# Graph network on one core: the repeat flag moves into the attention stage, and the first two node blocks hand their gather rows on earlier

## The chip, the cores and the metric

The kernel runs on one core of one Trainium2 chip. The metric is the device time of one execution in microseconds (us), as the median of several runs. TensorE is PE in the rows, VectorE is DVE, ScalarE is ACT, GpSimd is POOL, and SyncE is SP; a small q behind a name is that engine's queue of issued transfers.

## The reference, cut to what matters

Four graph layers follow one another over 3125 nodes of 128 features and 50000 edges; each one's result is added to its input and normalized. The second layer is the one that the change touches:

```
h   = (x @ W).reshape(N, 4, 32)                  # 4 heads of 32 channels
e   = leaky_relu(a_i . h[row] + a_j . h[col])    # per edge (and one self loop per node) and head
keep, for each node and head, the 8 greatest e   # repeated edges count one by one
alpha = softmax of the kept e over the node's edges
out = elu(sum over kept edges of alpha * h[col]) # 128 features per node
x   = layernorm(x + out)
```

## The kernel before, in words

The kernel is a row of stages. Each opens a block with a program for every engine, and at its end the semaphores are cleared and all engines meet at a barrier. The second graph convolution (`phase_conv2`) writes the tables `heads`, `score`, `aj` and `xn` to HBM. Then comes a small stage, `phase_many`, then `phase_attention`, then the first gated stage, `phase_gru0`.

`phase_many` answers one question with one bit: does any node have so many repeated edges that counting them by the short way is not exact? VectorE takes two maxima over the tile `more` and joins them (L1251, L1252, L1254), TensorE transposes the column of 128 (L504), VectorE copies it out of PSUM, reduces it and compares (L496, L498, L500), and SyncE stores the flag to the HBM word `many` (L508) and waits for it to land. The attention stage's VectorE loads that word into a register (`flagged`) and tests it once per block, in `weights`.

`phase_attention` goes over the nodes in 25 blocks of 128 (`KB`), and in each block over 4 heads.

- ScalarE makes the mask `none` of a block from the adjacency (`no_edges`, L1458), 128x3136.
- TensorE makes the scores of one head in 7 chunks of 448 columns: one product of `none` with `identb`, which puts -1e30 where there is no edge, and one of `ajp` with `pick`, which adds the score of the sending node (L1412, L1413). Two PSUM buffers take turns.
- ScalarE moves each chunk to SBUF (`evacuate`, L1451) and adds the node's own score behind them from the tile `score` (L1452). Even heads lie in `S0`, odd heads in a part of `g_parts`.
- VectorE finds the 8 greatest values (`greatest`, L1539) and their places (`places`, L1545), each a scan of 3137 columns.
- VectorE turns places into rows of the table `heads` (`row_numbers`, five small operations, L1562 to L1570), 16 columns, that is two heads or one half, at a time.
- GpSimd issues one indirect transfer per column (`gather`, L1365), 32 per block and 800 in all, into the one buffer `G`.
- VectorE computes the softmax weights (`weights`, `shares`), multiplies and sums each half of `G` (`combine`, L1652, L1655), adds the residual and normalizes; the result is split into three bf16 parts, and TensorE adds it to the sums of the next stage.

VectorE's order is written out by hand in `tile(i, before, old)`: the scans of block i, with the rest of block i-1 (`before`) and i-2 (`old`) placed between them. The lines that matter here:

```
greatest(i, 1)
...
places(i, 1)
if before is None:
    row_numbers(i, 0)
...
greatest(i, 2)
if before is not None:
    combine(before, 0)
    row_numbers(i, 0)
```

`combine(before, 1)` and `row_numbers(i, 1)` stand behind `places(i, 3)`, and `weights(i)` ends the tile. GpSimd may begin a half when the half's rows are there (`rowr0`, `rowr1`) and `combine` of the block before has emptied that half of `G` (`aw0`, `aw1`). Gathers are numbered 0 to 799 below: block 0 has 0 to 31, block 1 has 32 to 63.

At the start of the stage, VectorE, TensorE and ScalarE each wait for all 14 constants that GpSimd makes (`cst`) and for all five loads of SyncE (`in_`: four slices of `ajp`, then `score`), whichever of them they read first. SyncE's queue issues these five and then a load of `xb`.

Of the kernel before, what the change touches and what calls it, by code (L numbers as in the profile page):

```python
# [1238 lines left out]
def phase_many(nc, d):  # L1239


    with ExitStack() as ctx:
        m = Mem(nc, ctx, "ma")
        eighth, first, most = (m.sb(n, [P, 1]) for n in ("eighth", "first", "most"))
        v = m.sem("steps")
        vector, tensor, sync = to_flag(nc, m, d, "many", most, 1)
        block = ctx.enter_context(nc.Block())

        @block.vector
        def _(dve):  # L1250
            nc.vector.tensor_reduce(eighth[:], d["more"][:, :, TOPK - 1], AX.X, ALU.max).then_inc(v, 1)  # L1251
            nc.vector.tensor_reduce(first[:], d["more"][:, :, 0], AX.X, ALU.max).then_inc(v, 1)  # L1252
            dve.wait_ge(v, 2)
            vector(dve, nc.vector.scalar_tensor_tensor(out=most[:], in0=first[:], scalar=-2047.0, in1=eighth[:],  # L1254
                                                       op0=ALU.add, op1=ALU.max))

        @block.tensor
        def _(pe):
            tensor(pe)

        @block.sync
        def _(sp):
            sync(sp)


# [15 lines left out]
def phase_attention(nc, d):  # L1281
# [8 lines left out]
    with ExitStack() as ctx:  # L1290
# [29 lines left out]
        stage = m.sb("stage", [P, 3, D], BF16)  # L1320
        s_ps = [m.ps(f"s_ps{i}", [P, 512]) for i in range(SIDES)]
        t_ps = m.ps("t_ps", [P, 512])
        names = ("acc", "cst", "past", "past_sp", "past_pool", "in_", "nmr", "smm", "sev", "mx", "mi", "v", "own_in", "t", "relr", "exr", "rowr0", "rowr1", "gath0", "gath1", "aw0", "aw1", "or_", "negr", "ex2r",
# [8 lines left out]
        def _(pool):  # L1332
            kw = dict(allow_small_or_imprecise_dtypes=True)
            c = q["cst"]
            nc.gpsimd.iota(own[:], [[P, KB]], base=0, channel_multiplier=1, **kw).then_inc(c, 1)
# [5 lines left out]
            nc.gpsimd.memset(one[:], 1.0).then_inc(c, 1)  # L1341
# [3 lines left out]
            pool.wait_ge(c, 10)  # L1345
# [6 lines left out]
            pool.wait_ge(c, 13)  # L1352
# [3 lines left out]
            pool.wait_ge(c, 14)  # L1356

            def gather(i):

                for half in range(2):  # L1360
                    pool.wait_ge(q[f"rowr{half}"], i + 1)
# [6 lines left out]
            with pool.Fori(0, KB) as i:  # L1368
                gather(i)

        @block.sync
        def _(sp):
            for h in range(HEADS):
                sp.dma_start(ajp[3 * h:3 * h + 3, :], d["aj"][:, h, :]).then_inc(q["in_"], 16)
# [66 lines left out]
        def _(act):  # L1441
            act.wait_ge(q["in_"], 16 * (HEADS + 1))
            act.wait_ge(q["cst"], 14)
# [64 lines left out]

            no_edges(0, False)
            evacuate(0, 0)  # L1510
# [16 lines left out]
        def _(dve):  # L1527
            dve.sem_inc(q["mi"], 2)
            dve.wait_ge(q["cst"], 14)
            nc.vector.tensor_scalar(own[:], own[:], float(N - 1), float(-OWN), ALU.min, ALU.add).then_inc(q["v"], 1)  # L1530
            dve.wait_ge(q["in_"], 16 * (HEADS + 1))
# [24 lines left out]
            def row_numbers(i, half):  # L1556
# [14 lines left out]
                                       op0=ALU.mult, op1=ALU.add).then_inc(q[f"rowr{half}"], 1)  # L1571

# [123 lines left out]
            def tile(i, before, old):  # L1696
# [6 lines left out]
                places(i, 0)  # L1703
                if before is not None:
                    shares(before, 1)
# [20 lines left out]
                places(i, 2)  # L1726
                if old is not None:
                    normalize(old, 1)
# [747 lines left out]
```

## Time and profile before

| | us |
|---|---|
| median of 3 runs | 2565.99 |
| runs | 2561.58 to 2566.32 |
| the profiled execution's own time | 2565.41 |
| its span in the trace | 2563.6 |
| PE busy | 2038.4 (80%) |
| DVE busy | 1691.2 (66%) |
| POOL busy | 799.1 (31%) |
| ACT busy | 771.3 (30%) |

Busy shares are means over stages that differ. The attention stage lies between about 902 and 1970 us of the span, and nearly all of POOL's busy time is in it. Times in the rows are from the span's start.

### The profile page before, as it was taken

Reading aid. Unit: us, or ns where it says so; the run is one execution under the profiler, and the core shown is the slowest. Engines: PE = TensorE matmul, PEld = TensorE weight load, DVE = VectorE, ACT = ScalarE, POOL = GpSimd, SP = SyncE. Lnnn points to the kernel's source line nnn. Section 1 sums busy time; section 2 is a strip of 40 time slices with the busy share of each in tenths; the row PEclk is TensorE's granted clock in tenths of the full one; section 3 lists DMA queues with packets and bytes.
Section 4 is the critical chain, followed back from the end, with each engine's and each line's share of the span. In section 5 each row is a group of like instructions: output and inputs, shape, how many; then the busy total and the mean of one; then the engine's idle time right before and its main releaser. Section 6 shows DMA issues by size and latency. Waiting matters only on the chain. (4 is left out here: it accounts for less than half of the span.)

```text
span 2563.6 us, 37867 instructions
## 1 busy us (share of the span) xinstructions
PE 2038.4 (80%) x7917; PEld 811.1 (32%) x7918; DVE 1691.2 (66%) x3424; ACT 771.3 (30%) x1532; POOL 799.1 (31%) x854
## 2 busy tenths in 40 slices
PE   4888877759889877878777787878772988998998
PEld 2333333324446511212111121212111444544454
DVE  5877777759955569989888898988881432431112
ACT  1011222220001155555555554555540111221000
POOL 3000000000000037777777777777773000000000
PEclk8999999979979955555555555555555999998999
DMA  2222222231222101111111111111113232221100
GB/s 84 80 77 77 74 73 72 73 89 44 69 67 66 55 10 16 17 20 20 16 20 16 20 16 20 18 18 20 16 20 83 83 105 73 72 83 32 60 27 25
DMA packets 198284, 123.51 MB, mean 48 GB/s; under 512 B 33688, under 2 KB 197658, under 8 KB 198248
## 3 DMA queue, kind: packets, MB, share of 16 engines
q1 hardware_dynamic: 164770, 106.66, 14.4%
q0 software_dynamic: 25600, 13.16, 3.8%
q10 hardware_dynamic: 7878, 3.22, 0.5%
q8 instruction: 20, 0.33, 0.0%
q14 instruction: 16, 0.13, 0.0%
HBM read 92.81 MB, written 30.14 MB: 48 GB/s over the span
## 5 line engine op out<-in xcount | busy, mean ns | idle before, releaser
L1365 POOL DMA_INDIRECT g_parts<-heads,at_rowno x800 | 767.7, 960 | 283.8 <-issue 254.8
L808 PE MATMUL g_agg<-g_AT,g_parts 128*128 (+1 forms) x2625 | 527.7, 362 | 40.6 <-PEq L873 31.6
L1412 PE MATMUL at_s_ps<-at_none,at_identb 128*128 128x448 bf16 x700 | 376.5, 538 | 225.7 <-ACT g_parts L1451 130.8
L1413 PE MATMUL at_s_ps<-at_ajp,at_pick 12*128 12x448 bf16 x700 | 374.1, 534 | 0.0
L808 PEld LDWEIGHTS g_agg<-g_AT,g_parts 128*128 128x128 bf16 x2625 | 260.4, 100 | 299.4 <-issue 39.5
L439 PE MATMUL bd_cnt_ps<-bd_hot_hd,bd_hot_lo 128*128 128x512 bf16 x542 | 207.4, 390 | 96.0 <-DVE bd_hot_hd L411 67.0
L411 DVE TENSOR_SCALAR bd_hot_hd<-bd_codes,bd_shifts,gi_places 128x800 bf16<-128x800 int16 x542 | 260.9, 481 | 0.0
L1451 ACT COPY at_S<-at_s_ps 128x448 f32<-128x448 f32 x350 | 181.5, 532 | 172.3 <-PE at_s_ps L1413 120.9
L1412 PEld LDWEIGHTS at_s_ps<-at_none,at_identb 128*128 128x128 bf16 x700 | 75.8, 108 | 477.2 <-ACT g_parts L1451 230.6
L410 DVE TENSOR_SCALAR bd_hot_lo<-bd_low,gi_lows 128x128 bf16<-128x128 int16 x542 | 135.9, 251 | 134.8 <-issue 90.6
L1451 ACT COPY g_parts<-at_s_ps 128x448 f32<-128x448 f32 x350 | 181.0, 531 | 129.1 <-PE at_s_ps L1413 122.1
L469 ACT ACTIVATE g_AT<-bd_cnt_ps 128x800 f32 x98 | 82.0, 837 | 400.6 <-PE bd_seg_ps L445 400.6
L1539 DVE MAX8 at_top<-at_S 128x8 f32<-128x3137 f32 x50 | 170.6, 3413 | 26.2 <-ACT g_parts L1451 14.2
L445 PE MATMUL bd_seg_ps<-bd_ring,bd_hot_d 128*32 x1084 | 172.0, 280 | 3.9 <-SPq L1044 2.5
L1539 DVE MAX8 at_top<-g_parts 128x8 f32<-128x3137 f32 x50 | 171.0, 3420 | 0.0
L1545 DVE FIND_INDEX8 at_idx<-at_top,g_parts 128x8 uint32<-128x3137 f32 x50 | 171.0, 3419 | 0.0
L1545 DVE FIND_INDEX8 at_idx<-at_top,at_S 128x8 uint32<-128x3137 f32 x50 | 170.9, 3419 | 0.0
L541 POOL IOTA re_codes<- 128x800 int16 x1 | 0.8, 804 | 501.7 <-ACTq L524 501.7
L440 PE MATMUL bd_cnt_ps<-bd_hot_hd,bd_hot_lo 128*128 128x288 bf16 x542 | 155.8, 288 | 0.0
L1413 PEld LDWEIGHTS at_s_ps<-at_ajp,at_pick 12*128 12x128 bf16 x700 | 68.2, 97 | 263.6 <-issue 263.6
L439 PEld LDWEIGHTS bd_cnt_ps<-bd_hot_hd,bd_hot_lo 128*128 128x128 bf16 x542 | 52.0, 96 | 241.7 <-DVE bd_hot_hd L411 237.4
L445 PEld LDWEIGHTS bd_seg_ps<-bd_ring,bd_hot_d 128*32 128x32 f32 x1084 | 95.6, 110 | 100.5 <-issue 98.2
(348 smaller groups left out, 2044.7 us busy)
## 6 DMA issues: line engine op xcount, KB each, us to landing
bd_ring<-in_edge_attr SPq DMA_DIRECT2D x271, 128.0 KB, 2.2
g_parts<-heads,at_rowno POOLq DMA_INDIRECT x800, 2.4
g_parts<-ptab SPq DMA_DIRECT2D x12, 672.0 KB, 5.8
ptab<-g_stage SPq DMA_DIRECT2D x14, 336.0 KB, 2.9
c_inv<-inv SPq DMA_DIRECT2D x14, 224.0 KB, 3.2
c_xT<-xT SPq DMA_DIRECT2D x14, 224.0 KB, 2.7
g_meT<-meT SPq DMA_DIRECT2D x14, 224.0 KB, 2.5
g_ind<-ind SPq DMA_DIRECT2D x14, 224.0 KB, 4.6
```

The lines of the kernel that those rows point to most:

```text
L410: nc.vector.tensor_scalar(hot_lo[:, j, :], low[:], lows[:, at], None, ALU.is_equal)
L411: nc.vector.tensor_scalar(hot_hd[:, j, :], codes[:], shifts[:, bass.ds(w, 1)], places[:, at], ALU.add, ALU.is_equal).then_inc(hots[j], 1)
L439: nc.tensor.matmul(cnt_ps[u][:, 0, :], left, hot_hd[:, j, 0:512], start=first, stop=True, skip_group_check=True)
L440: nc.tensor.matmul(cnt_ps[u][:, 1, 0:KB * WIN - 512], left, hot_hd[:, j, 512:], start=first, stop=True, skip_group_check=True).then_inc(co ...
L445: ins = nc.tensor.matmul(seg_ps[u][:, 0:D + 1], hot_d[:, j, :], attr, start=opens and j == 0, stop=True, skip_group_check=True)
L808: ins = nc.tensor.matmul(out, d["parts"][:, k, part, :], d["AT"][:, k, bass.ds(c * CH, CH)], start=(k == 0 and part == 0), stop=(k == KB - ...
L1365: nc.gpsimd.indirect_dma_start(G[:, k, :], None, heads, bass.IndirectOffsetOnAxis(ap=rowno[:, k:k + 1], axis=0)).then_inc(q[f"gath{half}"] ...
L1412: nc.tensor.matmul(s_ps[n % SIDES][:, 0:CH], identb[:], none[:, cols], start=True, stop=False)
L1413: nc.tensor.matmul(s_ps[n % SIDES][:, 0:CH], pick[:, h, :], ajp[:, cols], start=False, stop=True).then_inc(q["smm"], 1)
L1451: nc.scalar.copy(S[h % 2][:, c * CH:(c + 1) * CH], s_ps[n % SIDES][:, 0:CH]).then_inc(q["sev"], 1)
L1539: nc.vector.max(top[:, h * TOPK:(h + 1) * TOPK], S[h % 2][:] if h % 2 == 0 else S[1]).then_inc(q["mx"], 1)
L1545: nc.vector.max_index(idx[:, h * TOPK:(h + 1) * TOPK], top[:, h * TOPK:(h + 1) * TOPK], S[h % 2][:] if h % 2 == 0 else S[1]).then_inc(q["m ...
```

## The change

The stage `phase_many` is taken out. Its work is done at the head of `phase_attention`, by the same engines in the same order, but without the copy out of PSUM, and with the store of the flag behind the six loads in SyncE's queue. VectorE waits for the stored flag before it loads it. GpSimd makes the constant `one` first, with a semaphore of its own; ScalarE makes the first mask when that is there, and waits for the other constants and for `score` behind the mask; TensorE waits for the constants and `ajp`, no longer for `score`. In block 0 the rows are numbered for one head at a time (`first_rows`, the same five operations on 8 columns) and GpSimd's 32 gathers of that block are written out ahead of its loop, 8 behind each head. In block 1 `combine(0, 0)` and `row_numbers(1, 0)` move from behind `greatest(1, 2)` to ahead of it.

```diff
-            nc.gpsimd.memset(one[:], 1.0).then_inc(c, 1)
+            nc.gpsimd.memset(one[:], 1.0).then_inc(q["one_r"], 1)
-            with pool.Fori(0, KB) as i:
+            for h in range(HEADS):
+                pool.wait_ge(q["rowq"], h + 1)
+                for k in range(h * TOPK, (h + 1) * TOPK):
+                    nc.gpsimd.indirect_dma_start(G[:, k, :], None, heads, bass.IndirectOffsetOnAxis(
+                        ap=rowno[:, k:k + 1], axis=0)).then_inc(q[f"gath{h // 2}"], 16)
+            with pool.Fori(1, KB) as i:
                 gather(i)
...
             sp.dma_start(xb[:], d["xn"][0:P, :]).then_inc(q["x_in"], 16)
+            sp.wait_ge(q["flag_r"], 1)
+            sp.dma_start(d["many"], flag[:]).then_inc(q["flag_out"], 16)
...
-            pe.wait_ge(q["cst"], 14)
-            pe.wait_ge(q["in_"], 16 * (HEADS + 1))
+            pe.wait_ge(q["most"], 1)
+            nc.tensor.transpose(t_ps[0:1, 0:P], xt[:, 2:3], d["ident"][:]).then_inc(q["most_turned"], 1)
+            pe.wait_ge(q["cst"], 13)
+            pe.wait_ge(q["aj_in"], 16 * HEADS)
...
-            act.wait_ge(q["in_"], 16 * (HEADS + 1))
-            act.wait_ge(q["cst"], 14)
+            act.wait_ge(q["one_r"], 1)
             no_edges(0, False)
+            act.wait_ge(q["cst"], 13)
+            act.wait_ge(q["in_"], 16)
             evacuate(0, 0)
...
-            dve.wait_ge(q["cst"], 14)
+            nc.vector.tensor_reduce(xt[:, 0:1], d["more"][:, :, TOPK - 1], AX.X, ALU.max).then_inc(q["most_v"], 1)
+            nc.vector.tensor_reduce(xt[:, 1:2], d["more"][:, :, 0], AX.X, ALU.max).then_inc(q["most_v"], 1)
+            dve.wait_ge(q["most_v"], 2)
+            nc.vector.scalar_tensor_tensor(out=xt[:, 2:3], in0=xt[:, 1:2], scalar=-2047.0, in1=xt[:, 0:1],
+                                           op0=ALU.add, op1=ALU.max).then_inc(q["most"], 1)
+            dve.wait_ge(q["most_turned"], 1)
+            nc.vector.tensor_reduce(rest[0:1, 0:1], t_ps[0:1, 0:P], AX.X, ALU.max).then_inc(q["most_v"], 1)
+            dve.wait_ge(q["most_v"], 3)
+            nc.vector.tensor_scalar(flag[:], rest[0:1, 0:1], 1.0, None, ALU.is_ge).then_inc(q["flag_r"], 1)
+            dve.wait_ge(q["cst"], 13)
             nc.vector.tensor_scalar(own[:], own[:], float(N - 1), float(-OWN), ALU.min, ALU.add).then_inc(q["v"], 1)
-            dve.wait_ge(q["in_"], 16 * (HEADS + 1))
+            dve.wait_ge(q["in_"], 16)
+            dve.wait_ge(q["flag_out"], 16)
             many = flagged(nc, dve, d, "many")
...
+            def first_rows(h):
+                V = nc.vector
+                part = slice(h * TOPK, (h + 1) * TOPK)
+                dve.wait_ge(q["mi"], h + 3)
+                V.tensor_copy(idxf[:, part], idx[:, part]).then_inc(q["rowq_v"], 1)
+                V.tensor_scalar(isown[:, part], idx[:, part], float(OWN), None, ALU.is_equal).then_inc(q["rowq_v"], 1)
+                V.tensor_copy(topc[:, part], top[:, part]).then_inc(q["rowq_v"], 1)
+                dve.wait_ge(q["rowq_v"], 4 * h + 3)
+                V.scalar_tensor_tensor(out=node[:, part], in0=isown[:, part], scalar=own[:, 0:1], in1=idxf[:, part],
+                                       op0=ALU.mult, op1=ALU.add).then_inc(q["rowq_v"], 1)
+                dve.wait_ge(q["rowq_v"], 4 * h + 4)
+                V.scalar_tensor_tensor(out=rowno[:, part], in0=node[:, part], scalar=float(HEADS), in1=headno[:, part],
+                                       op0=ALU.mult, op1=ALU.add).then_inc(q["rowq"], 1)
+                if h == HEADS - 1:
+                    dve.sem_inc(q["t"], 8)
...
                 places(i, 0)
+                if before is None:
+                    first_rows(0)
...
                 places(i, 1)
                 if before is None:
-                    row_numbers(i, 0)
+                    first_rows(1)
...
+                if second:
+                    combine(before, 0)
+                    row_numbers(i, 0)
                 greatest(i, 2)
-                if before is not None:
+                if before is not None and not second:
                     combine(before, 0)
                     row_numbers(i, 0)
...
             tile(0, None, None)
-            tile(1, 0, None)
+            tile(1, 0, None, True)
```

`first_rows(2)` stands behind `places(0, 2)` and `first_rows(3)` behind `places(0, 3)` in place of `row_numbers(0, 1)`.

## Rows read from the trace of the kernel before

**Rows 1.** The gathers' line: durations in ns (min/median/max), then waits before and behind.
```profile
L1365 POOL DMA_INDIRECT g_parts<-heads,at_rowno x800: 940/944/1464, 933.8 to 1956.3; - x160
  DVE at_rowno L1570: 29.0, 4
  DVE g_parts L1652: 116.7, 24
```

**Rows 2.** Timeline of POOL (start, us, engine line op): gathers 0, 31, 32, 64, 799.
```profile
933.84 1.12 POOL L1365 DMA_INDIRECT g_parts<-heads,at_rowno  x1 [28.04 <-DVE at_rowno L1570]
...
973.13 0.94 POOL L1365 DMA_INDIRECT g_parts<-heads,at_rowno  x1 [0.30 <-issue]
974.38 0.94 POOL L1365 DMA_INDIRECT g_parts<-heads,at_rowno  x1 [0.30 <-issue]
...
1014.73 0.94 POOL L1365 DMA_INDIRECT g_parts<-heads,at_rowno  x1 [0.30 <-issue]
...
1956.32 0.94 POOL L1365 DMA_INDIRECT g_parts<-heads,at_rowno  x1 [0.30 <-issue]
```

**Rows 3.** Timeline of DVE at the stage's end.
```profile
1959.16 0.69 DVE L1652 TENSOR_TENSOR g_parts<-g_parts,at_alpha 128x512 f32<-128x512 f32 x1 [20.30 <-DMA g_parts<-heads,at_rowno]
```

**Rows 4.** Timeline of several engines, from the flag's stage to the first evacuation.
```profile
898.88 0.20 DVE L1251 TENSOR_REDUCE ma_eighth<-gr_more 128x1 f32<-128x25 f32 x1 [1.72 <-PEq L60]
900.63 0.24 SPq L508 DMA_DIRECT2D many<-ma_flag  x1
902.50 1.21 SPq L1374 DMA_DIRECT2D at_ajp<-aj  x4
902.52 0.17 POOL L1335 IOTA at_own<- 128x25 f32 x1 [175.28 <-POOLq L60]
904.20 1.74 SPq L1376 DMA_DIRECT2D at_xb<-xn  x1
905.18 0.62 POOL L1353 TENSOR_SCALAR_AFFINE_SELECT at_pick<-at_pick 12x512 bf16<-12x512 bf16 x1
907.28 2.91 ACT L1458 ACTIVATE at_none<-g_AT,at_one 128x3136 bf16<-128x3136 bf16 x1 [11.88 <-DMA at_score<-score]
910.45 0.53 PE L1412 MATMUL at_s_ps<-at_none,at_identb 128*128 128x448 bf16 x1 [10.64 <-ACT at_none L1458]
911.50 0.53 ACT L1451 COPY at_S<-at_s_ps 128x448 f32<-128x448 f32 x1 [1.31 <-PE at_s_ps L1413]
```

**Rows 5.** Timeline of POOL around another flag's load, in an earlier stage.
```profile
542.60 0.80 POOL L541 IOTA re_codes<- 128x800 int16 x1 [501.68 <-ACTq L524]
...
546.76 2.75 POOL L739 IOTA rp_dest<- 128x3136 int16 x1 [2.51 <-POOLq L60]
```

**Rows 6.** Timeline of DVE, blocks 0 and 1 and the first half of block 2.
```profile
918.05 3.43 DVE L1539 MAX8 at_top<-at_S 128x8 f32<-128x3137 f32 x1 [12.04 <-ACT at_S L1452]
921.70 3.42 DVE L1545 FIND_INDEX8 at_idx<-at_top,at_S 128x8 uint32<-128x3137 f32 x1
...
932.12 0.17 DVE L1562 CAST at_idxf<-at_idx 128x16 f32<-128x16 uint32 x1
...
932.68 0.18 DVE L1570 SCALAR_TENSOR_TENSOR at_rowno<-at_node,at_headno 128x16 uint32<-128x16 f32 x1
...
950.08 3.43 DVE L1539 MAX8 at_top<-at_S 128x8 f32<-128x3137 f32 x1
...
964.26 3.42 DVE L1539 MAX8 at_top<-at_S 128x8 f32<-128x3137 f32 x1
967.60 0.67 DVE L1652 TENSOR_TENSOR g_parts<-g_parts,at_alpha 128x512 f32<-128x512 f32 x1
...
969.79 0.17 DVE L1570 SCALAR_TENSOR_TENSOR at_rowno<-at_node,at_headno 128x16 uint32<-128x16 f32 x1
...
986.07 3.43 DVE L1539 MAX8 at_top<-at_S 128x8 f32<-128x3137 f32 x1 [0.60 <-ACT g_parts L1451]
...
1006.19 0.17 DVE L1570 SCALAR_TENSOR_TENSOR at_rowno<-at_node,at_headno 128x16 uint32<-128x16 f32 x1
```

More of the change, by code:

```diff
@@ L1236, in _ @@
                     (products, turn, project), (3, 11, 19), prepare)
[L1239 to L1263, printed above, removed]
 EARLY = 5
@@ L1320, in phase_attention @@
         stage = m.sb("stage", [P, 3, D], BF16)
+        flag = m.sb("flag", [1, 1], I32)
         s_ps = [m.ps(f"s_ps{i}", [P, 512]) for i in range(SIDES)]
         t_ps = m.ps("t_ps", [P, 512])
-        names = ("acc", "cst", "past", "past_sp", "past_pool", "in_", "nmr", "smm", "sev", "mx", "mi", "v", "own_in", "t", "relr", "exr", "rowr0", "rowr1", "gath0", "gath1", "aw0", "aw1", "or_", "negr", "ex2r",
+        names = ("most", "most_turned", "most_v", "flag_r", "flag_out", "one_r", "aj_in", "rowq", "rowq_v", "acc", "cst", "past", "past_sp", "past_pool", "in_", "nmr", "smm", "sev", "mx", "mi", "v", "own_in", "t", "relr", "exr", "rowr0", "rowr1", "gath0", "gath1", "aw0", "aw1", "or_", "negr", "ex2r",
                  "x_in", "yr", "bn", "mvr", "sdr", "rsr", "xnr", "tr", "xtr", "hi", "r", "mid", "lo", "xt_out", "p_out")
@@ L1355, in _ @@
             heads = d["heads"].rearrange("n (h c) -> (n h) c", c=HC)
-            pool.wait_ge(c, 14)
+            pool.wait_ge(c, 13)
             def gather(i):
                 for half in range(2):
-                    pool.wait_ge(q[f"rowr{half}"], i + 1)
+                    pool.wait_ge(q[f"rowr{half}"], i)
                     pool.wait_ge(q[f"aw{half}"], i)
@@ L1373, in _ @@
             for h in range(HEADS):
-                sp.dma_start(ajp[3 * h:3 * h + 3, :], d["aj"][:, h, :]).then_inc(q["in_"], 16)
+                sp.dma_start(ajp[3 * h:3 * h + 3, :], d["aj"][:, h, :]).then_inc(q["aj_in"], 16)
             sp.dma_start(score[:], d["score"].rearrange("(i p) f -> p i f", p=P)).then_inc(q["in_"], 16)
             sp.dma_start(xb[:], d["xn"][0:P, :]).then_inc(q["x_in"], 16)
+            sp.wait_ge(q["flag_r"], 1)
+            sp.dma_start(d["many"], flag[:]).then_inc(q["flag_out"], 16)
             def store(i):
@@ L1694, in split_lo, with tile @@
                 nc.vector.tensor_tensor(stage[:, 2, :], rest[:], stage[:, 1, :], ALU.subtract).then_inc(q["lo"], 1)
-            def tile(i, before, old):
+            def tile(i, before, old, second=False):
                 greatest(i, 0)
@@ L1726, in tile @@
                 places(i, 2)
+                if before is None:
+                    first_rows(2)
                 if old is not None:
@@ L1734, in tile @@
                     split_lo(old)
-                if before is not None:
+                if before is None:
+                    first_rows(3)
+                else:
                     combine(before, 1)
-                row_numbers(i, 1)
+                    row_numbers(i, 1)
                 weights(i)
             tile(0, None, None)
-            tile(1, 0, None)
+            tile(1, 0, None, True)
             with dve.Fori(2, KB) as i:
@@ L2443, in make @@
                 phase_conv2(nc, d, w, repeats)
-            phase_many(nc, d)
             d["acc"] = carry.enter_context(nc.psum_tensor("acc", [P, 3, 512], F32))
```

4 lines of the change are left out of this document (2 added, 2 removed).

## The prediction, made before the changed kernel was run

> **What bounds the kernel now.** I read the page first, for the stage. POOL's busy time is nearly all on one line, the gathers, and its mean share of 31% hides that inside the attention stage it is hardly ever idle. So the second view is that line with its waits [rows 1]: in 800 gathers POOL waited for row numbers 4 times, 29.0 us in all, and 28.0 of these were ahead of gather 0 [rows 2]. VectorE, on the other hand, waited 24 times for gathered rows, 116.7 us in all [rows 1], and at the stage's end it stands 20.30 us until the last ones land [rows 3]. The reader is to see one unbroken string: from gather 0 at 933.84 to gather 799 at 1956.32, 1022.5 us over 799 steps, 1.28 us each. What follows the last gather (combine, normalize, the next stage's loads) hangs on it by a fixed distance. Hence the rule for this case: a change in the stage is worth what it moves gathers by, once POOL is no longer starved. Before gather 0 the chain is another: flag stage, barrier, loads, mask, scores, scan, row numbers [rows 4, 6].
>
> **Removing the flag's stage.** Its first VectorE operation starts at 898.88; the attention stage's first transfer goes out at 902.50 and its first constant starts at 902.52 [rows 4]. If the attention stage opens where the flag's did, all its engines begin 3.62 us earlier, about 898.88. The flag's own operations stay, less one copy; they run in VectorE's idle time ahead of its first scan (it waited 12.04 us for that scan's input [rows 6]).
>
> **The first mask and the first scores.** The loads and the constants keep their distances from the opening. `one` is ready at about 899.1, so the mask, 2.91 us long [rows 4], runs from about 899.2 to 902.1 instead of from 907.28, 4.78 us behind the opening. TensorE needs the mask, the constants (905.80 minus 902.52, so 3.28 behind the opening: 902.2) and `ajp`. The mask-to-product step was 910.45 minus the mask's end at 910.19, 0.26, so the first product starts at 902.4, unless `ajp` is late. Its landing is not shown. From above it is bounded by the moment at which all five loads were in, 4.78 behind the opening or 903.7, from below by the 1.21 us in which the four are issued, 900.1; I take 902.4 as not late, since `score` is issued last of the five. The first evacuation stood 1.05 behind the first product, so 903.45; but it now waits for `score` itself, 898.88 plus 4.78, that is 903.66. TensorE has meanwhile begun the second buffer, and the later chunks follow TensorE's pace, so I count the evacuation's chain as beginning between 903.45 and 903.66: 911.50 minus that is 7.84 to 8.05. With `ajp` only at 903.7 the first evacuation would be at 904.8, a gain of 6.7. I take **7.9**; the first scan moves from 918.05 to 910.15. Call this moment x; before it was 918.05.
>
> **The flag as a new wait.** VectorE now waits for the flag's store and loads it before the first scan; behind that wait stands everything VectorE does. The flag is computed by about 900.5, as before (before, its transfer went out at 900.63 [rows 4]), but in SyncE's queue it stands behind six loads. The last of them is issued from 904.20 for 1.74 us, that is to 3.44 behind the opening: 902.3. The old store was out at 900.63 and by 902.50 it had landed and the barrier was passed, 1.87 us, so the new one has landed by 904.2. A load of such a flag is not shown by itself; between the starts of two stages with only such loads and a branch between them lay 4.16 us [rows 5], barriers and four GpSimd constants included. That is the upper bound, and nothing the lower: VectorE is free between 904.2 and 908.4, ahead of x at 910.15 by 1.8 us at the least. Cost nothing; if the cover were gone, each microsecond later would cost one. The Trainium skill (DMA: Bandwidth & Descriptors, Latency and other measured facts) puts the floor of such a register load at about 0.6 us; by that VectorE would be ready at 904.8. No run here shows the load alone.
>
> **Row numbers head by head in block 0.** The five operations cost 932.86 minus 932.12, 0.74 us, for 16 columns [rows 6]; with 8 I take the same, since the operations are short either way (half of it from below). With the gap to the next scan I book 0.83 a group. Four groups take the place of two: tile 0 grows by 1.66 us. Head 0's places end at 925.12, x + 7.07; its rows are there at x + 7.8, and GpSimd, which stood 0.98 between row numbers (932.86) and gather 0 (933.84), starts at **x + 8.8**. Before it was x + 15.8. The other heads are numbered at about x + 15.6, 23.4 and 31.1, while their gathers come due at x + 18.9, 29 and 39: never late. The 32 gathers take 974.38 minus 933.84, 40.54 us [rows 2], so POOL could begin block 1 at x + 49.4.
>
> **Block 1's rows ahead of head 2.** Here it is starved. Tile 1 begins at 950.08, x + 32.03, and now at x + 33.69; its third scan began 14.18 us into the tile (964.26), and `combine` and the row numbers took from 967.60 to 969.96, 2.36. They now follow `places(1, 1)` at once, with some 0.14 for the step that `combine` waits for: rows at x + 33.69 + 14.18 + 0.14 + 2.36 = x + 50.4, gather 32 at **x + 51.35**, a pause of 2.0 us on POOL. Before it was 974.38, x + 56.33. So this pair of edits gives 4.98 us. Left behind `greatest(1, 2)` the rows would be 3.4 us later. The halves of G that `combine(0, 0)` needs are gathers 0 to 15, landed by about x + 30.
>
> **What comes due next.** Block 2: tile 2 began 35.99 us behind tile 1 and its first rows were there 20.29 us behind that (986.07, 1006.36) [rows 6]: now x + 33.69 + 36.1 + 20.3 = x + 90.1, and a GpSimd that had waited would start at x + 91.1. Gather 64 comes due 40.35 us behind gather 32 (1014.73 minus 974.38), at x + 91.7. That is a margin of only 0.6 us; in the kernel before it was over 8. I book nothing, with 1 us as the upper bound. From block 3 on VectorE, which has 116.7 us of waits over 24 blocks, 4.9 per block, gains on POOL again.
>
> **DVE against POOL.** Three of the four new groups run beside gathers. The longest gather of 800 took 1.46 us where the median is 0.94 [rows 1], so a group costs POOL at most 0.52, three 1.6, less than its pause of 2.0: nothing. The Trainium skill (SBUF — State Buffer, SBUF: two separate sides) speaks against this edit: a VectorE fp32 copy inside SBUF locks GpSimd out of writing descriptors until it is done, and an example there goes from 620 to about 3100 ns. By that figure three hits would be an estimated 7.4 us, 5.4 beyond the pause, and the sum below 7.5. The trace does not agree with such a size: none of the gathers, beside 50 groups with the same copy, was blocked by more than 0.52.
>
> **Sum.** 7.9 + 4.98 = 12.9 us, made against the profiled execution: 2565.41 - 12.9 = 2552.5. The median stands 0.58 above that execution, so 2553.1; I write **2553**. A measurement of this kernel can tell about 0.2%, 5.1 us, from no change; its own three runs lie 4.7 us apart.
>
> **The rivals.**
> - *Only the opening gains.* If VectorE's second tile is later than I have it (a score chunk or `combine` waits for something I don't see), gather 32 stays at x + 56 and the head-by-head edit ends in POOL's pause: 7.9, that is 2558. For it: the pause is real and each late microsecond of tile 1 or 2 goes straight through. Against it: all pieces of tile 1 are in the rows.
> - *The flag's wait replaces the wait removed.* If the tiny store waits its turn behind the 1.74 us load and lands 4 to 5 us later than booked, VectorE's first scan is at 913, and 3 us go: 2556. For it: the queue order. Against it: the 1.8 us of cover at the worst bound.
> - *Nothing is gained*, because something else than the gathers sets the stage's end, or what is gained returns later: 2566. Against it stand 20.30 us of waiting for the last gathers.
> - *The port.* If VectorE shut GpSimd out not only through a group's copy but through the scan behind it, 3.43 us [rows 6], three gathers of block 0 would lose 10.3 us, 8.3 beyond the pause: a gain of 4.6, 2561.4. The longest gather, 0.52 above the median, speaks against it. [...]
> - *Slower.* The 32 gathers of block 0 are now straight-line code that runs once. Were each a step dearer, because the instructions must be brought in afresh, block 0 would be longer. It decides from (12.9 + 2.0 + 5.1) / 31 = 0.65 us per gather, 1.9 us a step instead of 1.25; at 2.5 us a step 31 steps cost 38.8, less 2.0 of pause and 12.9 of gain: 2590. Against it: the loop's first pass was as fresh, and its 31 steps took 39.3 us [rows 2], 1.27 each.
>
> **Chances and range.** Forecast, a gain of 9 to 16 us: 0.80. Only the opening 0.05 and flag 0.03 (both faster too), port 0.01, nothing gained 0.07, slower 0.04. So faster 0.88, same 0.08, slower 0.04. The range: from below, no pause on POOL at block 1 (2.0 more), an opening of 8.05, and 2 us for the spread of runs: 2549. From above, `ajp` late (1.2), block 2 starved (1.0), half the port's bound (0.8), and 2 us of spread give 2558, and the likelier rivals lie at 2556 to 2558: 2559.
>
> **What would show it.** In the trace of the changed kernel: the first mask starts near 899.2 and the first evacuation near 903.6; the first scan near 910.2 with VectorE's wait ended by the evacuation and not by a transfer; gather 0 near 919.0; gather 32 near 961.5 behind a pause of about 2 us that row numbers end; gather 64 near 1001.9 with no pause; gather 799 near 1943.4; the same distance from there to the end. The prediction is wrong if the mask's wait is merely handed to `score` or the flag, if gathers of block 0 are dearer than 1.25 to 1.3 us a step, or if POOL waits again in blocks 2 or 3.

## The result, and the profile of the changed kernel

| | before | changed |
|---|---|---|
| median | 2566.12 us (6 runs, 2561.58 to 2569.16) | 2548.60 us (6 runs, 2546.64 to 2554.16) |
| ratio, 95% interval | | 0.9932 [0.9919, 0.9945] |
| profiled execution, its own time | 2565.41 | 2554.16 |
| its span | 2563.6 | 2552.5 |
| PE / DVE / POOL / ACT busy | 2038.4 / 1691.2 / 799.1 / 771.3 | 2030.5 / 1694.7 / 796.3 / 771.7 |

The change makes the kernel 17.4 us faster, with an interval from 14.1 to 20.8. The forecast was a gain of 12.9 us and a time of 2553, the range 2549 to 2559: the measured median lies 0.4 us below that range.

The rows of the changed kernel that answer to the earlier ones, first the gathers' lines (the 32 of block 0 now have one of their own, L1345; the columns are those of [rows 1]):

```profile
L1339 POOL DMA_INDIRECT g_parts<-heads,at_rowno x768: 938/944/1437, 964.8 to 1944.3; - x192
  DVE at_rowno L1564: 3.6, 3
  DVE g_parts L1663: 110.8, 23
...
L1345 POOL DMA_INDIRECT g_parts<-heads,at_rowno x32: 940/944/1119, 922.0 to 960.9; - x32
```

The timeline of the opening, to be laid beside [rows 4] and the first scan of [rows 6]:

```profile
901.15 1.23 SPq L1353 DMA_DIRECT2D at_ajp<-aj  x4
901.28 0.20 DVE L1513 TENSOR_REDUCE at_xt<-gr_more 128x1 f32<-128x25 f32 x1 [1.81 <-PEq L60]
901.28 2.91 ACT L1439 ACTIVATE at_none<-g_AT,at_one 128x3136 bf16<-128x3136 bf16 x1 [3.58 <-POOL at_one L1309]
904.77 0.28 SPq L1357 DMA_DIRECT2D many<-at_flag  x1
905.57 0.53 PE L1395 MATMUL at_s_ps<-at_none,at_identb 128*128 128x448 bf16 x1 [3.37 <-DMA at_ajp<-aj]
906.75 0.53 ACT L1432 COPY at_S<-at_s_ps 128x448 f32<-128x448 f32 x1 [2.57 <-PE at_s_ps L1396]
913.18 3.43 DVE L1533 MAX8 at_top<-at_S 128x8 f32<-128x3137 f32 x1 [8.52 <-ACT at_S L1433]
```

The reader is to see three things. The stage opens with the flag's first operation, as assumed (this execution reached that point 2.40 us later than the earlier one, 901.28 against 898.88, in code that did not change, so distances count and not times from the start). The first product waits for a transfer, `ajp`, and not for the mask. And the first scan is still ended by the last evacuation, not by the flag: the flag's wait is hidden.

The timeline of POOL, for gathers 0, 31, 32 and 799, beside [rows 2]:

```profile
922.01 1.12 POOL L1345 DMA_INDIRECT g_parts<-heads,at_rowno  x1 [17.57 <-DVE at_rowno L1579]
...
960.88 0.94 POOL L1345 DMA_INDIRECT g_parts<-heads,at_rowno  x1 [0.30 <-issue]
964.76 0.94 POOL L1339 DMA_INDIRECT g_parts<-heads,at_rowno  x1 [2.94 <-DVE at_rowno L1564]
...
1944.34 0.94 POOL L1339 DMA_INDIRECT g_parts<-heads,at_rowno  x1 [0.30 <-issue]
```

Gather 0 stands 8.83 us behind the first scan and gather 32 stands 51.58 behind it, where 8.8 and 51.35 were forecast; the pause at gather 32 is there, 2.94 - 0.30 = 2.6 us against 2.0 foreseen. From gather 0 to 31 it took 38.87 us, 0.4 less than in the kernel before. At the stage's end VectorE waits for the last gathers as it did before [rows 3]:

```profile
1947.19 0.69 DVE L1663 TENSOR_TENSOR g_parts<-g_parts,at_alpha 128x512 f32<-128x512 f32 x1 [20.30 <-DMA g_parts<-heads,at_rowno]
```

What was not foreseen lies between these marks.

### The profile page after: what moved, and what is told of

The parts are those of the page before. It is cut to its first block and busy times, and to the rows that moved or that the text cites. A ratio compares the mean times of both kernels' runs of the same rounds, so it can differ in the third digit from the quotient of the medians.

```text
span 2552.5 us, 37847 instructions
## 1 busy us (share of the span) xinstructions
PE 2030.5 (80%) x7917; PEld 809.5 (32%) x7918; DVE 1694.7 (66%) x3433; ACT 771.7 (30%) x1532; POOL 796.3 (31%) x854
## 3 DMA queue, kind: packets, MB, share of 16 engines
q1 hardware_dynamic: 164770, 106.66, 14.4%
## 5 line engine op out<-in xcount | busy, mean ns | idle before, releaser
L1339 POOL DMA_INDIRECT g_parts<-heads,at_rowno x768 | 734.6, 957 | 248.9 <-issue 245.3
L1533 DVE MAX8 at_top<-at_S 128x8 f32<-128x3137 f32 x50 | 170.6, 3413 | 17.4 <-ACT g_parts L1432 8.7
```

Source lines behind the costliest of these rows:

```text
L1339: nc.gpsimd.indirect_dma_start(G[:, k, :], None, heads, bass.IndirectOffsetOnAxis(ap=rowno[:, k:k + 1], axis=0)).then_inc(q[f"gath{half}"] ...
L1533: nc.vector.max(top[:, h * TOPK:(h + 1) * TOPK], S[h % 2][:] if h % 2 == 0 else S[1]).then_inc(q["mx"], 1)
```

## Where the time went: the stage cut into five stretches

From here on each trace is cut at the flag's first operation, the first scan, gathers 32, 64 and 799, and the next stage's first load (`g_inv`). The kernel before was traced three times and the changed one three times, so scatter between executions can be seen. "Rest of the kernel" is what follows the attention stage. Microseconds:

| trace | flag to scan | scan to 32 | 32 to 64 | 64 to 799 | 799 to next stage | sum | rest of the kernel |
|---|---|---|---|---|---|---|---|
| before | 19.17 | 56.33 | 40.35 | 941.59 | 15.01 | 1072.45 | 592.27 |
| before (e5) | 19.21 | 56.32 | 40.34 | 941.10 | 15.16 | 1072.13 | 590.52 |
| before (e12) | 19.38 | 56.32 | 40.34 | 941.28 | 15.05 | 1072.37 | 592.64 |
| changed | 11.90 | 51.58 | 40.14 | 939.44 | 14.97 | 1058.03 | 593.19 |
| changed (e1) | 11.10 | 51.56 | 40.12 | 937.61 | 14.52 | 1054.91 | 587.06 |
| changed (e13) | 11.83 | 51.57 | 40.13 | 940.08 | 14.72 | 1058.33 | 590.80 |

Against the mean of the three traces of the kernel before, the stage lost 14.0 to 17.4 us, 15.2 in the mean: 7.6 at the opening, 4.8 up to gather 32, 0.2 in block 1, 2.3 in gathers 64 to 799 and 0.3 at the end. Ahead of the stage nothing differs in the mean: the flag's first operation starts at 899.7 in the three traces before and at 899.6 in the three changed ones.

The rest of the kernel is the same code, and its length varies by 6 us from trace to trace. In e1 it took 5.2 us less than in the first trace of the kernel before. The two rows below are that stretch in the two traces, before and then e1 (length, then busy time and count of PE, PEld, DVE, ACT and POOL, the granted clock, DMA share, GB/s): the same instructions, and PE busy 4.9 us less, at a granted clock of 0.95 instead of 0.94.

```profile
1971.33:2563.60 592.27, 527.08 (x2389) 280.09 (x2389) 166.06 (x387) 77.68 (x121) 0.31 (x3) 0.94 0.23 68
```

```profile
1952.54:2539.60 587.06, 522.18 (x2389) 278.42 (x2389) 166.07 (x387) 77.69 (x121) 0.31 (x3) 0.95 0.23 68
```

A difference of 2 us between two medians can thus come from there; seventeen traces of thirteen programs have this stretch between 586.9 and 593.2.

## The experiments

All gains are against the kernel before on the same chip, in us, with the 95% interval, worked out from the ratio and its interval. e12 to e15 were run once each, for their traces, and have no gain.

| | kernel | gain | stage sum in its trace |
|---|---|---|---|
| e1 | changed, once more | 16.4 [13.1, 19.7] | 1054.91 |
| e2 | opening only | 13.6 [10.3, 16.9] | 1061.40 |
| e3 | row numbers only | 6.2 [3.6, 8.7] | 1064.81 |
| e4 | changed, block 1 not ahead | 14.4 [11.3, 17.4] | 1058.37 |
| e5 | before, against itself | -0.3 [-2.6, 2.1] | 1072.13 |
| e6 | flag inside, old waits | 5.4 [3.1, 7.7] | 1067.38 |
| e7 | changed, no pause | 16.9 [13.6, 20.5] | 1054.58 |
| e8 | changed, three small operations more on VectorE | 13.6 [10.0, 16.9] | 1060.71 |
| e9 | e7 with one load of ajp | 18.5 [14.9, 21.8] | 1054.44 |
| e10 | changed, product in two pieces | 13.3 [10.0, 16.9] | 1058.61 |
| e11 | before, one operation moved | -0.3 [-3.1, 2.3] | 1071.02 |
| e12, e13 | before and changed, traces | | 1072.37, 1058.33 |
| e14 | before, three small operations more | | 1071.43 |
| e15 | changed, twelve small operations more | | 1060.52 |

### The parts of the change

**e1, the changed kernel again.** No edit.

> The changed kernel once more, unedited. Theory A (the profile: the stage gives 14.4 us from its opening to the next stage's first load, and what the median of the first six runs showed beyond that is scatter of unchanged stages): 14 to 15 us below the kernel before. Theory B (unchanged stages run faster too, by some 3 us, in every execution): 17 to 18 us below. Both: the first product again waits for ajp, about 4.4 us behind the stage's opening.

It came out between the two theories, 16.4, with an interval that takes in both. In its trace the stage alone is 17.4 us shorter than the mean of the kernel before, but the traced execution was e1's fastest (2541.27 against a median of 2546.26), and the stage's mean gain over three traces is 15.2. So theory B isn't needed, and it isn't refuted: about 1 us of 16.4 and 2 of 17.4 lie outside what the stage shows. In this trace `ajp` landed earlier, and `score` is the one that ends ScalarE's wait, 4.94 us behind the opening (902.44 - 897.50), close to the 4.78 of the prediction:

```profile
897.50 1.24 SPq L1353 DMA_DIRECT2D at_ajp<-aj  x4
902.44 1.21 ACT L1432 COPY at_S<-at_s_ps 128x448 f32<-128x448 f32 x2 [1.90 <-DMA at_score<-score]
```

**e2, the opening alone, and e3, the row numbers alone.** In e2 `first_rows` and the reordering are undone; e3 is the kernel before with just these two.

```diff
...
-            tile(1, 0, None, True)
+            tile(1, 0, None)
```

> Only the opening: flag inside the stage and relaxed waits, row numbers by halves and block 1 in the old order. Theory A: first scan 12.0 us behind the opening as in the changed kernel (19.3 before), gather 0 then at 15.8 behind the first scan, 7.3 us below the kernel before. Theory B: 10 to 11 us below, if the three extra microseconds come with the stage taken out. A third theory, that the gathers run smoother since VectorE's operations meet them elsewhere (2.15 us in the changed kernel's profile from gather 64 to 799): then this depends on the edit, and gather 64 to 799 takes either 941.6 as before or about 939.4.

> Only the row numbers: block 0 head by head and block 1 ahead of head 2; the flag's stage and the old waits stay. Theory A: first scan as before (19.3 us behind the flag stage's opening), gather 0 at 8.8 behind it, gather 32 at 51.6 behind it instead of 56.3, so 4.8 us below the kernel before, up to 7 if the gathers also run smoother. Theory B: 5 as well.

In e2 the first scan stood 11.20 behind the flag's first operation (8.0 less than before) and gather 0 stood 15.81 behind the scan, the old distance. In e3 it was 19.20 and 8.83, and gather 32 at 51.96. So the two parts do just what they were said to do, and don't touch each other. But both also shortened gathers 64 to 799, to 938.62 and 938.57, though neither changes anything there. That is the first sign of a third term: it is had once, by either part. It isn't the stage taken out that brings it, since e3 keeps that stage. The gains point the same way (e2 and e3 19.8 together, e1 16.4), but their intervals are too wide to show it.

**e4, block 1's rows behind the third scan again.** The edit is the one line shown above and nothing else, in the changed kernel.

> The changed kernel with combine and row numbers of block 1 back behind the third scan. Gather 32 comes 3.4 us later (pause of 5.6 instead of 2.2 us on GpSimd), and the time is 3.4 us above the changed kernel, 11 below the kernel before by theory A, 14 by theory B. If the pause didn't matter the time would be that of the changed kernel.

Gather 32 stood 54.79 behind the scan, 3.2 later than in the changed kernel. The sum of the stage was 1058.37 against 1057.09 in the mean of the three, only 1.3 more, as this trace had a short opening (11.12) and short gathers (937.90). The time can't be told from that of e1. The step is shown in the trace; a gain in the time is not.

**e6, the flag inside and nothing else.** The changed kernel with the row numbers as in e2, and with the waits of TensorE and ScalarE put back; of ScalarE:

```diff
             act.wait_ge(q["one_r"], 1)
-            no_edges(0, False)
             act.wait_ge(q["cst"], 13)
+            act.wait_ge(q["aj_in"], 16 * HEADS)
             act.wait_ge(q["in_"], 16)
+            no_edges(0, False)
```

> The flag is worked out inside the stage, but ScalarE and TensorE wait for constants and all five loads as before, and the row numbers stay as before. By the sum of the prediction 3.6 us below the kernel before: the first scan 15.6 us behind the opening. If an extra comes with the removed stage itself (another code layout, 2 to 3 us on gathers 64 to 799), 6 to 7 us below.

The first scan stood 15.63 behind the flag: 3.6 us for the stage taken out, to the tenth, and so 4.4 of e2's 8.0 for the waits. Gathers 64 to 799 took 939.24 here.

### The third term: what VectorE is doing when a gather starts

A step from one gather to the next is 1.25 us in most of the 735 between 64 and 799. Seven are longer by 1.7 each (they come every 112 gathers, in every trace: 11.6 to 12.5 us in all). The others that are dear (more than 1.26 us) are counted here for each trace, with what they cost together beyond the common step:

| trace | dear steps | their cost, us | common step, us | 64 to 799 |
|---|---|---|---|---|
| before, e5, e12 | 61, 61, 55 | 11.9, 11.9, 11.8 | 1.248 | 941.6, 941.1, 941.3 |
| changed, e1, e13 | 35, 37, 35 | 9.7, 8.2, 10.3 | 1.248 | 939.4, 937.6, 940.1 |
| e2, e3, e4 | 40, 54, 38 | 9.3, 9.2, 8.7 | 1.248 | 938.6, 938.6, 937.9 |
| e6 | 41 | 8.3 | 1.251 | 939.2 |
| e7, e9 | 43, 40 | 9.4, 9.4 | 1.249 | 938.8, 939.1 |
| e8 (changed, three more) | 67 | 10.9 | 1.251 | 942.2 |
| e15 (changed, twelve more) | 41 | 11.8 | 1.249 | 941.9 |
| e14 (before, three more) | 39 | 9.2 | 1.248 | 938.9 |
| e11 (before, one moved) | 36 | 9.3 | 1.248 | 939.0 |
| e10 (changed, two pieces) | 71 | 10.4 | 1.248 | 940.4 |

The three traces of the kernel before agree within 0.5 us, and all three of the changed one lie below: the term belongs to the kernels. The cost is what counts and not the number of dear steps: e3 has 54 of them, nearly as many as the kernel before, and costs no more than e2.

A meeting is a gather that starts while VectorE is in the midst of certain operations. In the kernel before, gather 360 (number 8 of block 11, counted from 0; the expectations call it the eighth) starts while VectorE works on the first step of the residual, 128x128 from two tiles:

```profile
1394.45 0.28 DVE L1666 SCALAR_TENSOR_TENSOR g_parts<-g_parts 128x128 f32<-128x128 f32 x1
```

```profile
1394.51 1.05 POOL L1365 DMA_INDIRECT g_parts<-heads,at_rowno  x1 [0.30 <-issue]
1395.86 0.94 POOL L1365 DMA_INDIRECT g_parts<-heads,at_rowno  x1 [0.30 <-issue]
```

In the changed kernel, VectorE's turn from one looped tile to the next takes 0.39 us and not the 0.62 of the kernel before (e2 and e6 0.50, e3 0.52). The turn is the idle time ahead of a block's first scan. It isn't a wait for ScalarE, which the rows name: `S0`, which this scan reads, was filled over 2.8 us earlier in each block looked at, and in the changed kernel ScalarE's copy nearest to the scan ends only behind its start. Here it is in the kernel before and then in the changed one:

```profile
1391.01 3.43 DVE L1539 MAX8 at_top<-at_S 128x8 f32<-128x3137 f32 x1 [0.62 <-ACT g_parts L1451]
```

```profile
1380.29 3.43 DVE L1533 MAX8 at_top<-at_S 128x8 f32<-128x3137 f32 x1 [0.39 <-ACT g_parts L1432]
```

No line of that loop's head was changed; only the code around it. In the changed kernel the same operation is over by 1384.01, and gather 360 starts at 1383.98 and lasts 0.94:

```profile
1383.73 0.28 DVE L1677 SCALAR_TENSOR_TENSOR g_parts<-g_parts 128x128 f32<-128x128 f32 x1
```

```profile
1383.98 0.94 POOL L1339 DMA_INDIRECT g_parts<-heads,at_rowno  x1 [0.30 <-issue]
```

How long a gather is held can be read exactly. In all seventeen traces, of 380 gathers from number 64 on that started inside a 128x512 product, 360 were longer than the common 0.944 us by more than 0.01, and each by what was left of the product less 0.13 us; the first step of the residual follows the same line (0.22 to 0.23 left at 1394.51, 0.11 longer). Of 7593 that started inside a scan 28 were longer, and of 361 inside the 128x64 sum behind the product none. So busy time on VectorE as such holds nothing up.

The turn then explains the number 8 gathers. In most blocks the first step of the residual, 0.28 long, begins 0.05 us ahead of gather 8 in the kernel before, so 0.23 is left, and less 0.13 that makes 0.10 (measured 0.11); it begins 0.14 ahead in e3, which leaves 0.01 (measured 0.02), and 0.26 ahead in the changed kernel, which leaves nothing.

Summed from gather 64 on, the product's meetings cost 7.6 to 8.5 us in the kernel before and 7.6 to 9.3 in the changed one, the first residual step's 1.9 to 2.3 and then nothing, and those of the subtraction that fills `rest` 1.4 to 1.6 and then 0.3 to 0.6.

The Trainium skill (SBUF — State Buffer, Who interferes with whom) says that a VectorE operation with two inputs in SBUF and a GpSimd one that reads SBUF contend. These rows agree: the product, the residual's steps and the subtraction all have two inputs. They aren't the only ones here, as 29 of 403 gathers that started inside the one-input 128x128 `tensor_scalar` were longer too, by 0.05 in the mean. The prediction weighed only what more of VectorE's work could cost; that the kernel before already paid some 12 us in such meetings, and that a shift could give part of it back, is what it had not thought of.

**e8, e14, e15: VectorE later by a little in every looped tile.** Small memsets are put at the head of each; VectorE has waits to spare. From the product at a block's end to the next first scan it took 5.61 us in the changed kernel, 5.85 in e8 and 6.19 in e15, and 5.82 in the kernel before and 5.94 in e14.

```diff
             def tile(i, before, old, second=False):
+                if old is not None:
+                    for k in range(3):
+                        nc.vector.memset(nap[:, k:k + 1], 0.0)
                 greatest(i, 0)
```

> The changed kernel with three memsets of one element per partition on VectorE at the head of each looped tile, about 0.25 us in all; the result is the same. VectorE has 4 to 5 us of waits per block, so its work as such costs nothing. Theory C (which operations of VectorE a gather meets sets its length): the turn of the loop is again as long as in the kernel before (0.39 plus 0.25 against 0.62 us), the eighth gathers are dear again, and gathers 64 to 799 take some 2 us more. If the meeting doesn't matter: no change.

> The kernel before with the three memsets of e8 at the head of each looped tile. If VectorE's place against the gathers sets their length: gathers 64 to 799 differ from 941.1 to 941.6 by 1 us or more, either way, and other gathers of a block are the dear ones. If not: 941 to 942.

> The changed kernel with twelve memsets at the head of each looped tile, some 0.9 us, still well within VectorE's 4 to 5 us of waits per block. If the place of VectorE's operations counts: the dear gathers of a block lie elsewhere than in e8 and the sum differs from both 942.2 (e8) and 937.6 to 939.4. If more VectorE work as such makes gathers dear: dearer than e8.

The same three memsets took the cost of the dear steps in the changed kernel from 8.2 to 10.3 up to 10.9, and in the kernel before from 11.9 down to 9.2. In e14 the residual's first step begins 0.14 us behind gather 8 in most blocks and meets it no more. Added work that lowers the cost is what shows that the place counts and not the amount of work. The two runs on the changed kernel would not have shown it: with twelve memsets (e15) the cost is 11.8, more than with three, as the other theory asks too, though it falls on other gathers (number 20 of a block, which meets the product for the first half of `G`). e8 was to bring back the dear number 8 gathers. It did so in part (9 met the residual's first step, 0.6 us in all), and number 10 or 11 was newly dear (10 meetings with its second step, 1.3 us):

```profile
1385.39 0.28 DVE L1680 SCALAR_TENSOR_TENSOR g_parts<-g_parts,at_xb 128x128 f32<-128x128 f32 x1
```

```profile
1384.16 0.95 POOL L1339 DMA_INDIRECT g_parts<-heads,at_rowno  x1 [0.31 <-issue]
1385.41 1.08 POOL L1339 DMA_INDIRECT g_parts<-heads,at_rowno  x1 [0.30 <-issue]
```

And 2 us of e8's 942.2 are not meetings at all: the common gather of that trace was 0.003 us longer, as in e6 (medians 947 ns against 944). What makes that is open. So meetings account for about 1.5 of the 3.1 us by which e8's gathers are longer than the changed kernel's.

**e11: one operation moved, in the kernel before.**

```diff
-                if old is not None:
-                    residual(old, 0)
                 places(i, 0)
+                if old is not None:
+                    residual(old, 0)
```

> The kernel before with one operation moved: the first step of the residual (128x128, two inputs) behind places(i, 0) instead of ahead of it. In the kernel before it meets the eighth gather of each block, which is 0.08 us dear on average. Theory C: the eighth gathers are no longer dear, gathers 64 to 799 take 939 to 940 instead of 941.1 to 941.6, and the time falls by about 2 us. If another operation is the partner: another gather of the block is dear in its place and the time stays.

The trace did as expected: 36 dear steps instead of 61, 939.03. The time didn't: a loss of 0.3 with an interval that reaches just to a gain of 2.3. Half of it is seen in the trace, since from gather 799 to the next stage it took 16.20 us and not 15.1, so that the stage gained 1.3; e14 gave 1.2 back there too. Why that last stretch is longer in them (15.6 to 15.9 in e6, e8 and e15 as well) is open. Meetings explain the length of the gathers, then, but a kernel that has fewer of them need not be faster by the whole of it.

**e10: the largest meeting.** The second gather of most blocks (number 1 from 0) meets the product of `combine` for the second half of `G` and is 0.3 us longer in the mean. In the kernel before, gather 353:

```profile
1385.19 0.69 DVE L1652 TENSOR_TENSOR g_parts<-g_parts,at_alpha 128x512 f32<-128x512 f32 x1 [5.17 <-DMA g_parts<-heads,at_rowno]
```

```profile
1385.36 1.34 POOL L1365 DMA_INDIRECT g_parts<-heads,at_rowno  x1 [0.30 <-issue]
```

In e10 that product is done in two pieces.

```diff
-                nc.vector.tensor_tensor(G[:, part, :], G[:, part, :], alpha[:, part]...
+                for j in range(pieces):
+                    ins = nc.vector.tensor_tensor(G[:, at, :], G[:, at, :], alpha[:, at]...
```

> The changed kernel with combine's product of the second half of G done in two pieces of four... of 8 columns each instead of one of 16. It starts when the last gather of a block has landed, and so nearly always just ahead of the second gather of the next block, which is 0.3 us dear on average (7 us over the stage). Theory C with the product as the blocker: the gather waits only for the rest of a piece, its excess falls from 0.3 to under 0.15, and the stage is 3 to 5 us shorter. If something else makes that gather dear: its excess stays, and the time with it, since VectorE has waits to spare for one more instruction.

```profile
1374.12 0.76 DVE L1666 TENSOR_TENSOR g_parts<-g_parts,at_alpha 128x256 f32<-128x256 f32 x2 [5.17 <-DMA g_parts<-heads,at_rowno]
...
1376.79 0.43 DVE L1614 TENSOR_TENSOR at_same<-at_idxf,gr_again 128x256 f32<-128x256 f32 x1
```

```profile
1374.28 1.08 POOL L1339 DMA_INDIRECT g_parts<-heads,at_rowno  x1 [0.30 <-issue]
1375.66 0.94 POOL L1339 DMA_INDIRECT g_parts<-heads,at_rowno  x1 [0.30 <-issue]
1376.91 1.12 POOL L1339 DMA_INDIRECT g_parts<-heads,at_rowno  x1 [0.30 <-issue]
```

The product is the partner: the second gather's excess fell from 0.3 to 0.11 us in the mean. But the gathers behind it now started 0.3 earlier, and the fourth became dear by 0.11 in its place: it starts at 1376.91, inside a comparison of two 128x256 inputs. Dear steps rose to 71, their cost did not fall (10.4), and the 3 to 5 us expected were not won.

### Fixed points, and two further versions

> The kernel before, unedited, against itself: ratio 1. Its trace tells what of the differences belongs to the executions. Theory A (scatter): the stretch from the next stage's first load to the end takes either about 587.5 us, as in three of the traces so far, or about 592.5, as in three others, the kernel before among them; gathers 64 to 799 take between 937.5 and 942. Theory C (the kernel before has dearer gathers by its own timing): gathers 64 to 799 take 941.6 again, with the eighth gather of each block dear by 0.08 on average.

> The kernel before, a third trace. If the length of its gathers 64 to 799 belongs to the kernel: 941.1 to 941.6 us again. If it is scatter between executions: anything from 937.5 to 942.

> The changed kernel, a third trace. Belongs to the kernel: 937.6 to 939.4 us for gathers 64 to 799; scatter: anything from 937.5 to 942. The first scan 11.1 us behind the opening if that is the rule, 11.9 if the first profile was.

The kernel before repeats itself within 0.5 us on its gathers, as the theory of meetings asks; the changed one within 2.5, all below. The first scan was 11.8 to 11.9 behind the flag in two of three traces of the changed kernel and 11.1 in the third, as in most of the variants; which load lands last decides it.

**e7, without the pause.** Block 1's first half is numbered head by head too, `combine(0, 0)` comes ahead of block 1's second scan, and block 2's first rows ahead of its third:

```diff
+            greatest(1, 0)
+            shares(0, 0)
+            places(1, 0)
+            for k in range(1, 4):
+                shares(0, k)
+            combine(0, 0)
+            first_rows(0, 1)
+            greatest(1, 1)
+            places(1, 1)
+            first_rows(1, 1)
...
+            tile(2, 1, 0, True)
```

> The changed kernel, with block 1's first half also numbered head by head, combine(0, 0) ahead of the second scan of block 1, block 1's gathers written out, and block 2's first rows ahead of its third scan. GpSimd's pause of 2.2 us at gather 32 goes; gather 32 comes 49.4 us behind the first scan instead of 51.6, gather 64 at 89.7 instead of 91.7. So 2.2 us below the changed kernel if nothing starves in block 2; the same time if the pause only moves to gather 48 or 64.

**e9, with one transfer for `ajp` as well**, from a table that lies by head in HBM.

```diff
-            for h in range(HEADS):
-                sp.dma_start(ajp[3 * h:3 * h + 3, :], d["aj"][:, h, :]).then_inc(q["aj_in"], 16)
+            sp.dma_start(ajp[:], d["aj"].rearrange("h a n -> (h a) n")).then_inc(q["aj_in"], 16)
```

> e7 (no pause at gather 32) and, besides, the sending scores loaded with one transfer instead of four, from a table laid out by head in HBM. ajp was the last thing that the first product waited for in the changed kernel, 3.6 to 4.4 us behind the opening, and score the last for the first evacuation, 4.9. With three issues less, both come 0.9 us earlier: first evacuation 4.0 behind the opening, first scan 10.2 instead of 11.1, and the time 0.9 below e7, unless one transfer of 12 rows lands later than four of 3, in which case nothing or a loss.

In both, gather 32 stood 48.9 us behind the first scan, 2.6 less, and gather 64 at 89.6, 2.1 less. In e9 `ajp` was no longer what the first product waited for (constants were, 3.36 behind the opening), but the first scan came only 10.86 behind the flag. The 10.2 expected for it was missed. The times, 16.9 and 18.5, can't be told from the changed kernel's 16.4 and 17.4, and the sums of the stage, 1054.58 and 1054.44, from the lowest of its three traces (1054.91).

## Why the prediction missed, step by step

- **The bound.** Right. The stage is the string of gathers, and VectorE waited 20.30 us for the last ones in the changed kernel too (row at 1947.19).
- **The opening.** 3.6 for the stage taken out: right (e6, 3.6). The waits: 4.3 were booked, 4.4 measured in e2. The sum, 7.9, against 7.3, 8.1 and 7.4 in the three traces of the changed kernel, 7.6 in the mean (from 19.2). One piece was wrong: `ajp` was taken to be in time, and it is what the first product waits for, 4.42 us behind the opening in the first trace, within the bound of 4.8. Where the first product starts 3.5 to 3.7 behind the opening, in six traces, the first scan comes 11.0 to 11.2 behind the flag; where it starts 4.3 to 4.4 behind, in three, 11.8 to 11.9.
- **The flag.** Right: nothing. It never ended VectorE's wait.
- **Head by head, and block 1 ahead.** Booked 4.98, measured 4.8 (56.3 to 51.6). Gather 0 at 8.8, right. The pause on POOL was 2.6 and not 2.0; it is part of the 51.6, and 0.4 of the difference is that block 0's gathers were done sooner.
- **Block 2.** Booked nothing; gather 64 came at 91.7 behind the first scan in all three traces, as worked out, and without a pause.
- **DVE against POOL.** Here it failed. The step asked only what the new groups of operations could cost the gathers of block 0, and booked nothing. The changed kernel's gathers 64 to 799 took 939.0 us in the mean of three traces instead of 941.3: 2.3 us less, because the meetings with VectorE cost 8.2 to 10.3 us and not 11.8 to 11.9. The range took in half a loss from the port, and no gain from it. The clue stood in the prediction's own figures: 1.28 us a step over 799 steps against the 1.25 of a plain one is 24 us beyond plain steps, and it was not taken apart. Half of it is the seven late gathers, half is meetings. The longest gather, 1.46, bounds one meeting but says nothing of their sum. What shifted VectorE, the shorter turn of its loop, could not be foreseen from the rows.
- **The rest.** Stage gains in the traces come to 15.2, which is 2.3 more than the 12.9 booked. The first measurement gave 17.4 and e1's 16.4, each with 3.3 to either side. What is beyond 15.2, 2.2 us of the first measurement, is not explained and isn't shown to be more than scatter of the other stages, which took 586.9 to 593.2 us behind the attention; that the rest is a little shorter in the changed kernel (590.4 in the mean of three against 591.8) can't be excluded. The allowance of 2 us for the spread of runs did not cover it on top of the gathers.
- **The rivals.** Slower, nothing gained, only the opening, the flag and the port as a loss: none occurred. Straight-line gathers were not dearer: the 31 steps of block 0 took 38.87 us, 1.25 each, where the loop's first pass had taken 39.3.

With 2.3 more for the gathers the forecast would have been 2550.8 and the lower end of the range 2546.7, with the measured 2548.6 inside.

## What to carry to other kernels

Where one engine's string of equal steps sets a stage, the price of a step is a term of the sum: read how many steps are dearer than the common one, and what the other engine does at their start, and put both signs of it into the range. A shift of 0.1 to 0.25 us on an engine that has time to spare changed what meetings cost by 1.5 us upwards in one kernel and by 2.7 downwards in the other, so a gain of that size is an accident of the code's place and not a merit of the edit. Cut the stage at marks and trace each kernel more than once, since medians of six runs could not tell apart what the marks did.

## What the runs showed of the hardware

- A gather that starts inside a two-input VectorE operation is longer by what is left of that operation less 0.13 us (360 of 380 for the 128x512 product, mean 0.37); inside a scan it is not (28 of 7593 were longer), nor inside the 128x64 sum (0 of 361).
- VectorE's turn from one looped tile to the next took 0.39 (changed), 0.50 (e2, e6), 0.52 (e3) or 0.62 us (before) in kernels whose loop heads are the same and whose surrounding code differs; it repeated to 0.01 in the traces of one kernel. What in the surrounding code sets it is open.
- Every 112th indirect transfer of the stage starts about 1.7 us late: 1.8 to 2.5 instead of 0.30 us of idle time at gathers 113, 225, 337 and so on in every one of the seventeen traces, 12 us of the stage.
- In two executions, e6 and e8, the common gather was 3 ns longer than in the fifteen others (947 ns against 944 or 945), 2 us over the stage.
